# Int8 cross attention: scores made once from whole-number keys, key scales multiplied in on the way to SBUF

**Profiler page.** How to read it: one execution, slowest core, us unless ns; L and a number is a source line. 1 busy time by engine, 2 the same in 40 slices (tenths; PEclk the granted TensorE clock), 3 DMA queues, 4 the chain that set the end, 5 groups by cost and what they waited for, 6 DMA issues and landing times. The chain is left out here.

```text
span 2522.5 us, 31207 instructions
## 1 busy us (share of the span) xinstructions
PE 2260.2 (90%) x11472; PEld 1543.8 (61%) x11472; DVE 1773.8 (70%) x3387; ACT 1212.1 (48%) x1981; POOL 547.0 (22%) x391
## 2 busy tenths in 40 slices
PE   3689999999999999896996988888878779899998
PEld 3566666666666665475773455545555347677776
DVE  7759876877777778777996866766667753644444
ACT  5743566666666566533331124566767853211111
POOL 6400133333333333450000014222141300000000
PEclk9899999999999999998997999999999989899999
DMA  4231101000010100014444000000000023656661
GB/s 152 105 157 42 38 17 30 12 27 30 9 30 16 31 9 13 1 42 163 171 176 192 1 22 10 1 10 1 10 1 1 22 113 109 230 207 233 221 235 66
DMA packets 47623, 186.42 MB, mean 74 GB/s; under 512 B 6064, under 2 KB 10928, under 8 KB 37232
## 3 DMA queue, kind: packets, MB, share of 16 engines
q1 hardware_dynamic: 47472, 184.43, 20.2%
HBM read 174.71 MB, written 9.70 MB: 73 GB/s over the span
## 5 line engine op out<-in xcount | busy, mean ns | idle before, releaser
L411 PE MATMUL wide_a<-wide_w,ctxT 128*128 128x256 f32 (+1 forms) x2048 | 438.2, 367 | 2.3 <-POOL wide_eps L380 2.3
L411 PEld LDWEIGHTS wide_a<-wide_w,ctxT 128*128 128x128 f32 x2048 | 368.8, 191 | 76.8 <-issue 35.7
L393 POOL TENSOR_TENSOR wide_sums<-wide_sums,wide_s 128x512 f32<-128x512 f32 x224 | 301.7, 1347 | 462.0 <-ACT wide_s L541 448.8
L436 PE MATMUL wide_scores<-wide_q,wide_keysT 128*128 128x512 f32 x512 | 239.9, 606 | 12.6 <-ACT wide_s L537 12.6
L446 PE MATMUL wide_o<-wide_s,wide_values 128*128 128x512 f32 x512 | 232.3, 597 | 3.5 <-ACT wide_s L541 3.5
L537 ACT COPY wide_s<-wide_scores 128x512 f32<-128x512 f32 x256 | 148.6, 586 | 175.9 <-PE wide_scores L436 165.4
L1813 DVE TENSOR_REDUCE int_peaks<-int_a 128x1 f32<-128x1024 f32 x128 | 156.1, 1222 | 92.3 <-PE int_a L1536 91.1
L1536 PE MATMUL int_a<-int_keys,int_qrows 96*128 96x512 bf16 x512 | 150.9, 391 | 58.7 <-DVE int_peaks L1813 32.4
L436 PEld LDWEIGHTS wide_scores<-wide_q,wide_keysT 128*128 128x128 f32 x512 | 88.3, 190 | 149.1 <-ACT wide_s L537 87.8
L1688 ACT ACTIVATE int_prob<-int_a,int_shift,int_qscale 128x1024 uint8<-128x1024 f32 x128 | 155.6, 1217 | 49.5 <-PE int_a L1536 49.3
L599 DVE TENSOR_TENSOR wide_top<-wide_top,wide_s 128x512 f32<-128x512 f32 x240 | 165.8, 691 | 15.2 <-ACT wide_s L537 9.4
(11 more groups left out here) (424 smaller groups left out, 4221.8 us busy)
## 6 DMA issues: line engine op xcount, KB each, us to landing
moe_gate_up<-hbm_m_gu SPq DMA_DIRECT2D x34, 1408.0 KB, 6.2
moe_down<-hbm_m_down_a SPq DMA_DIRECT2D x34, 512.0 KB, 6.9
causal_wqkv<-hbm_wqkv SPq DMA_DIRECT2D x8, 1536.0 KB, 6.6
ctxT<-hbm_ctxT SPq DMA_DIRECT2D x4, 2048.0 KB, 15.9
ctxT<-hbm_wproj SPq DMA_DIRECT2D x8, 1024.0 KB, 7.9
ctxT_again<-hbm_ctxT SPq DMA_DIRECT2D x4, 2048.0 KB, 21.0
wide_unit<-hbm_ffn_units SPq DMA_DIRECT2D x27, 256.0 KB, 2.6
ffn_early<-wide_unit SPq DMA_DIRECT2D x27, 256.0 KB, 2.0
```

What stands on the lines that cost most here:

```text
L393: ins = pool.tensor_tensor(sums[0][:, :], before, part[:, j, :], ALU.add)
L411: mm = pe.matmul(a[h][:, j, cols], ctxT[:, kc, t * P:(t + 1) * P], w[g % 2][:, kc, cols], start=(kc == 0), stop=(kc == KC - 1))
L436: pe.matmul(sp_[j % 2][:, :], keysT[:, j, :], q[:, :], start=True, stop=True).then_inc(s_s, 1)
```

**Old kernel.**

| | us |
|---|---|
| time, median of 3 (2527.4 to 2530.53) | 2529.54 |
| span of the profiled execution | 2522.5 |
| TensorE busy over the span | 2260.2 (90%) |
| VectorE busy over the span | 1773.8 (70%) |
| ScalarE busy over the span | 1212.1 (48%) |
| first and last exponential of the stage start at | 1555.8 and 2039.6 |

**Task.**

```python
def _L1_xattn_ref(x, cond, Wq, bq, Wkv, bkv, Wp, bp):
    def _fq_sym(x, axis):
        s = jnp.max(jnp.abs(x), axis=axis, keepdims=True) / 127.0
        s = jnp.maximum(s, 1e-08)
        q = jnp.clip(jnp.round(x / s), -127.0, 127.0) * s
        return x + jax.lax.stop_gradient(q - x)
    ...
    q = _fq_sym(q, axis=-1)      # a scale for each token and head
    k = _fq_sym(k, axis=-1)      # a scale for each context token and head
    v = _fq_sym(v, axis=2)       # a scale for each column
    attn = jnp.einsum('bhqd,bhkd->bhqk', q, k)
    attn = jax.nn.softmax(attn.astype(jnp.float32), axis=-1)
    attn = _fq_unsigned(attn, axis=-1)
    out = jnp.einsum('bhqk,bhkd->bhqd', attn, v)
    out = jnp.transpose(out, (0, 2, 1, 3)).reshape(B, N, C)
    return out @ Wp + bp
```

**Patch.** Keys are kept as whole numbers in bf16, and a group's four heads stand in one 128-row tile, 32 rows a head. Their scales are turned as well, written to DRAM, and read back as rows that are the same in all 128 partitions, half a head (2048 tokens) at a time, in three buffers. Scores are made once; one VectorE instruction multiplies a piece of 1024 by its row of scales, writes it to SBUF (three buffers of 2048) and finds its maximum; ScalarE takes the exponential from SBUF, 2048 at a time. The split into three parts is gone from ScalarE and GpSimd. All casts of turned probabilities go to ScalarE, but for a quarter of them in the last group. One rounding pass each of keys and values is dropped.

```diff
-        keys = st.sb("keys", [P, HC, SC], BF16)
+        keys = [st.sb(f"keys{i}", [P, SC], BF16) for i in range(2)]
-        rest = [st.sb(f"rest{i}", [P, DM]) for i in range(KD)]
+        whole = [st.sb(f"whole{i}", [P, DM], BF16) for i in range(KD)]
+        rows = [st.sb(f"rows{i}", [P, SC // 2]) for i in range(3)]
+        kept = [st.sb(f"kept{i}", [P, SC // 2]) for i in range(3)]
-        parts = [st.sb(f"parts{i}", [P, 4, HC, 3, HD], BF16) for i in range(NS)]
...
         def cast_on_vector(h, j):
-            return j % (2 if h // HC + 1 == CC else 4) == 0
+            return h // HC + 1 == CC and j % 4 == 0
...
+                def store_scales(c, n):
+                    g = c * NS + n
+                    evacuated(sp, ("key turned", c, n))
+                    sp.dma_start(scale_dram[c, n].rearrange("h t p -> (h t) p"), scale_rows[g % 2][:, :]).then_inc(s_stored[g % 2], 16)
+
+                def load_rows(h, half):
...
+                    src = scale_dram[c, half * (NS // 2):(half + 1) * (NS // 2), h % HC, :, :].rearrange("n t p -> n (t p)")
+                    sp.dma_start(rows[r % 3][:, :].rearrange("p (n x) -> p n x", n=NS // 2), src.partition_broadcast(P)).then_inc(s_rows[r % 3], 16)
...
-                        mm = pe.matmul(wide[n % 2][:, z * 512:(z + 1) * 512], qrows[0:3 * HD, h, t * P:(t + 1) * P],
-                                       keys[0:3 * HD, h % HC, j * 512:(j + 1) * 512], start=True, stop=True)
+                        mm = pe.matmul(wide[n % 2][:, z * 512:(z + 1) * 512], qrows[i * HD:(i + 1) * HD, c, t * P:(t + 1) * P],
+                                       keys[c % 2][i * HD:(i + 1) * HD, j * 512:(j + 1) * 512], start=True, stop=True)
...
-                def exponential(u, p):
+                def exponential(u, half):
...
-                    act.activation(prob[u % 4][:, p * 1024:(p + 1) * 1024], wide[n % 2][:, :], ACT.Exp,
+                    act.activation(prob[u % 4][:, half * (SC // 2):(half + 1) * (SC // 2)], kept[(2 * u + half) % 3][:, :], ACT.Exp,
...
-                    link(dve.tensor_scalar(k, k, -127.0, ROUND_INT, ALU.max, ALU.add))
-                    dve.scalar_tensor_tensor(out=in_blocks, in0=in_blocks, scalar=ROUND_INT, in1=spread(stat[:, 1, :]),
-                                             op0=ALU.subtract, op1=ALU.mult).then_inc(s_kf, 1)
+                    dve.tensor_scalar(whole[n % KD][:, :], k, ROUND_INT, ROUND_INT, ALU.add, ALU.subtract).then_inc(s_kw, 1)
...
-                    dve.tensor_reduce(peaks[u % 2][:, p:p + 1], wide[n % 2][:, :], AX.X, ALU.max).then_inc(s_ad, 1)
+                    dve.tensor_tensor_reduce(out=kept[k % 3][:, cols], in0=wide[n % 2][:, :], in1=rows[r % 3][:, cols], scale=1.0,
+                                             scalar=-3.0e38, op0=ALU.mult, op1=ALU.max, accum_out=peaks[u % 2][:, p:p + 1]).then_inc(s_ad, 1)
...
     for u in range(nu * cc):
-        for p in range(ns // 2):
-            order.append(("second", u, p))
+        for p in range(half):
+            if p % 2 == 0:
+                order.append(("exponential", u, p // 2))
             order += at[u * ns + 2 * p]
-            if u + 2 < nu * cc:
-                order.append(("first", u + 2, p))
+            if u + 1 < nu * cc:
+                order.append(("score", u + 1, p))
+                if u % 2 == 0 and p % 2:
+                    h, z = divmod(u + 3 + p // 2, 2)
+                    if h < heads:
+                        order.append(("rows", h, z))
             order += at[u * ns + 2 * p + 1]
             if u >= 2:
-                order += values_steps((u - 2) * ns // 2 + p)
+                order += values_steps((u - 2) * half + p)
```

More of the change, by code:

```diff
@@ L1297, in int8_cross_attention_stage, with part, scale_part, spread_part @@
         xq = a[2:4]
-        o, r = vp[:, 0:TOK], vp[:, TOK:]
-        def pairs(m):
-            return b[m % 2][:, 0:512].bitcast(U8).rearrange("p (n z) -> p n z", z=2)
+        def part(e):
+            return b[e % 2][:, 0:512]
+        def scale_part(e):
+            return b[e % 2][0:4 * HC, 512:512 + 2 * P].bitcast(F32)
+        def spread_part(e):
+            return b[e % 2][:, 0:2 * TOK].bitcast(F32)
+        def fold_part(e):
+            return b[e % 2][:, 2 * TOK:4 * TOK].bitcast(F32)
+        def pairs(e):
+            return part(e).bitcast(U8).rearrange("p (n z) -> p n z", z=2)
         def query(u):
@@ L1306, in cast_on_vector @@
         def cast_on_vector(h, j):
-            return j % (2 if h // HC + 1 == CC else 4) == 0
+            return h // HC + 1 == CC and j % 4 == 0
         order = int8_order(HC, CC, NS)
-        use_a, use_b, done_a, done_b = {}, {}, {}, {}
+        TURNS = ("turn", "key turned", "value turned", "query turned", "finish")
+        use_a, use_b, done_b = {}, {}, {}
         for step in order:
-            what, _, i = step
-            if what in ("first", "second"):
+            if step[0] == "score":
@@ L1314, in int8_cross_attention_stage @@
                 use_a[step] = len(use_a)
-            if what in ("turn", "key turned", "value turned", "query turned"):
+            if step[0] in TURNS:
                 use_b[step] = len(use_b)
-        tiles = [(s[0], s[1], s[2] // 4) for s in order if s[0] == "key product" and s[2] % 4 == 0 or s[0] == "value product" and s[1] >= 1 and s[2] % 4 == 0
-                 or s[0] == "finish"]
-        counts = {"a act": 0, "a dve": 0, "b act": 0, "b dve": 0}
+        tiles = [(s[0], s[1], s[2] // 4) for s in order if s[0] == "key product" and s[2] % 4 == 0 or s[0] == "value product" and s[1] >= 1 and s[2] % 4 == 0]
@@ L1320, in int8_cross_attention_stage @@
+        counts = {"act": 0, "dve": 0}
         for step in order:
             what, x, i = step
[L1322 to L1338, removed]
+            if what in TURNS:
+                who = "dve" if what == "turn" and cast_on_vector(x, i) or what == "query turned" and i % 2 or what == "finish" else "act"
+                counts[who] += 2 if what == "key turned" else 1
+                done_b[use_b[step]] = (who, counts[who])
@@ new lines, in int8_cross_attention_stage @@
+        names = ("a_done a_dve exp b_done b_act b_dve v_int k_whole k_scale peak scale "
+                 "dve v_done v_copied summed sums_copied fold k_done k_kept "
+                 "eps var std normed x_turned xT_act xT_dve q_done q_kept q_rounded projected value_scale values_pool pool")
+        (s_a, s_ad, s_exp, s_b, s_ba, s_bd, s_vq, s_kw, s_ks, s_pk, s_sc,
+         s_dve, s_vm, s_vc, s_sum, s_sumc, s_fold, s_kd, s_kk,
+         s_eps, s_var, s_std, s_norm, s_xt, s_xa, s_xd, s_qm, s_qk, s_qr, s_xo, s_vs, s_vp, s_pool) = (st.sem(n) for n in names.split())
@@ L1340, in int8_cross_attention_stage, with exponentials, evacuated @@
         s_wq, s_wp = st.sem("wq_loaded"), st.sem("wp_loaded")
+        s_stored = [st.sem(f"scales_stored{i}") for i in range(2)]
+        s_rows = [st.sem(f"rows_loaded{i}") for i in range(3)]
         wp = wq
         bp = kf[0]
-        def exponentials(h):
-            return done_a[use_a["second", 2 * h + 1, NP - 1]][1]
+        def exponentials(u, half):
+            return 2 * u + half + 1
+        def evacuated(engine, step):
+            who, seen = done_b[use_b[step]]
+            engine.wait_ge(s_ba if who == "act" else s_bd, seen)
@@ L1359, in load_values @@
                     sp.dma_start(vbias[:, :], A["x_bv"][c]).then_inc(s_wv, 16)
+                def store_scales(c, n):
[3 more added lines that the diff above has]
+                def load_rows(h, half):
+                    r = 2 * h + half
+                    c = h // HC
+                    for i in range(2):
+                        sp.wait_ge(s_stored[i], 16 * (c * NS // 2 + NS // 4 * (half + 1)))
+                    if r >= 3:
+                        ph, phalf = divmod(r - 3, 2)
+                        sp.wait_ge(s_ad, use_a["score", 2 * ph + 1, 2 * phalf + 1] + 1)
+                    src = scale_dram[c, half * (NS // 2):(half + 1) * (NS // 2), h % HC, :, :].rearrange("n t p -> n (t p)")
+                    sp.dma_start(rows[r % 3][:, :].rearrange("p (n x) -> p n x", n=NS // 2), src.partition_broadcast(P)).then_inc(s_rows[r % 3], 16)
@@ L1361, in _ @@
                 sp.dma_start(wq, A["x_wq"]).then_inc(s_wq, 16)
                 sp.dma_start(bq, A["x_bq"]).then_inc(s_wq, 16)
[L1363 to L1369, removed]
+                for step in order:
+                    what, x, i = step
+                    if what == "key turned":
+                        store_scales(x, i)
+                    elif what == "rows":
+                        load_rows(x, i)
+                    elif what == "key kept" and i == NS - 1 and x + 1 < CC:
+                        load_keys(x + 1)
+                    elif what == "value kept" and i == NS - 1 and x + 1 < CC:
+                        load_values(x + 1)
+                    elif what == "value turned" and x == CC - 1 and i == NS - 1:
```

(120 more changed lines are left out.)

157 lines of the change are left out of this document (60 added, 97 removed).

**Forecast.** No engine was full in the first three groups, TensorE closest; ScalarE and VectorE set the last. Three groups saving 90 us and the last perhaps 10 made 95 to 100 us: 2433 us, between 2398 and 2490.

**Effect.** Change in run time: -4.2%.

The kernel takes 2422.28 us in place of 2528.47 (medians of the same comparison); the ratio is 0.9584 with a 95% interval of 0.957 to 0.9597, a gain of 106 us. The profiled executions span 2522.5 and 2420.4 us, and their traces place 102 us of it.

The account below looks back on a forecast made before the run.

Parts of the forecast that it names:

- The sum: Whole kernel: three groups save 90 us and the last perhaps 10, in all 95 to 100 us, giving 2433 us.
- busy at 85% as now: First three groups: TensorE, at 87 us of work, keeps its busy share, so a group takes 102 us, 30 less.
- The matmul terms: TensorE per group: 64 fewer score matmuls save 18 us, key transposes from 128 to 32 about 7; scale transposes return some 2.
- The casts: First three groups: eight casts of turned probabilities leave VectorE (10 us) and go to ScalarE (8 us).
- The multiplication with its maximum: VectorE: 32 maxima a group become multiplications with a maximum, at 1.3 us against 1.22.
- The way to a slower kernel: Multiplication with maximum at half rate, 2.45 us: VectorE holds some 115 us a group, about 2560 us; slower 0.11.
- The double exponential: ScalarE: even at 2.4 us for each, ScalarE stays below 75 us a group.
- The last group: Set by ScalarE and VectorE; fewer vector casts and no double hold on PSUM save perhaps 10 us.
- The terms for VectorE and ScalarE: Last group: these two engines set it; fewer vector casts and no double PSUM hold save perhaps 10 us.
- Before the first unit: Start of the stage: the split's chain goes, a store and load of scale rows come in; counted as zero.
- The row loads: Loads of scale rows, 1 MB each, have more than 10 us each and should hide.

**Why the prediction was right in the total and wrong in how TensorE gets there.**

The main cause: in the first three groups the change takes work out of the queues of TensorE, VectorE and ScalarE at once, and most of TensorE's waits for the other two end. There 93 of the 102 us lie that the traces show; TensorE's busy time fell by 41 us and its idle time by 52. Putting the VectorE casts, a second issue of each score matmul and the long key path (four times the transposes, four more ScalarE copies a tile) back into the new kernel brought these groups from 315.9 to 395.2 us, 79 of the 93, though scores still passed PSUM once. Singly, the casts put back cost 34 us there and the score matmuls 32; the key path was run only together with them.

One part stays open. In the old kernel the score matmuls waited 40 us in these groups for a PSUM piece that VectorE (20.7) or ScalarE (19.7) still held. With the work put back they waited for none, and TensorE was busy 66 us more and idle only 13 us more than in the new kernel. So beside the old work the end of these waits, with all else that was not put back, is worth the 14 us that did not come back; what it is worth beside the lighter lists was not run. Not put back are the second pass through PSUM, the GpSimd chain of the split, the rounding passes, the single key buffer and the old order of steps. Shorter exponentials in the old kernel, which cut ScalarE's part of the waits from 19.7 to 3.9 us, saved 8 us of the three groups.

Single reliefs in the old kernel do not add up to the gain. Taking three quarters of the first-pass score columns out of it alone saved 7 us of the three groups, shorter exponentials alone 8, the casts moved alone 15. Each engine works through its list in order, and much of what one gets rid of it spends waiting for the next: with 8 us of matmul work less, the second group was only 3 us shorter and TensorE idle 5 us longer. (The granted clock was 0.96 there in place of 0.98, so part of the difference may be the clock's.)

Point by point:

- The sum, some 95 to 100 us and 2433 us, came out at 106 us and 2422, inside the range of 2398 to 2490. Of it, 90 us were expected of the three groups; they gave 93. The groups were taken as 132 us before and 102 after; on average they were 136 and 105.
- That is luck in part, as two errors cancel. The prediction scaled TensorE's work to 110 us a group, took 23 off, and kept TensorE "busy at 85% as now". The second group had 118.9 us before and 103.0 after, a fall of 16, and TensorE is busy 96% of it; at 85%, 103.0 us would have made a group of 121 us and a gain of 18. The step that failed is the constant share. The prediction itself read the gaps as score matmuls waiting for a piece that ScalarE or VectorE still held, and then kept them, though the change also relieves these engines; idle time fell from 20.7 to 3.9 us. The matmul terms were about right by rows: the score group went from 36.7 us of busy time in this group to 19.4, the key transposes from 9.8 to 3.1, with 2.2 for the scales. But other rows grew by 2 us, and records of different groups overlap, so that these 22 us were only 16 in the engine's busy time.
- The casts were booked as 10 us of VectorE time on an engine that was not full, and so as no gain of their own. Put back alone, they cost 11 us a group on average: in the second group the next turn of the probabilities waited 4.4 us for the cast's place in VectorE's queue. These waits were there before as well, 16.5 of TensorE's 65 idle us in the three groups, and the prediction's reading of the gaps left them out.
- VectorE was to come to 78 us a group and came to 78.3 in the second. ScalarE was to fall from 88 to below 75; there it fell from 93.9 to 79.4, a miss on an engine that was busy 74% of that group.
- The multiplication with its maximum was put at 1.3 us; it takes 1.221 and 0.083 for the accumulator. The way to a slower kernel, twice the time, did not come; its 2560 us rests on gaps that the prediction does not size. The Trainium skill, in "Vector Engine (DVE) Microarchitecture Reference", section "Points that are easy to get wrong", says that one layout of two-source VectorE instructions runs at half rate when both sources lie in SBUF and neither is bf16. Here one source is PSUM, and 1024 fp32 columns in 1.221 us show no such halving; a form with both in SBUF was not run.
- The double exponential was bounded by 2.4 us; it takes 2.097.
- The last group was to save 10 us and saved 4. The terms for VectorE and ScalarE were right in direction (57.9 to 52.3 and 66.9 to 60.9 us busy), but the prediction left TensorE's clock out: it was granted 0.96 there before and 0.51 after, mostly the lower level of 1.2 GHz. With the score matmuls issued twice in this group, too, and the old share of casts, it stayed at 0.50 and the group took 13.5 us longer than with those casts alone. A score matmul's row took 611 ns in the last group after, against 382 in the second. What the lower clock alone costs the group was not measured.
- Before the first unit nothing was counted; the first exponential came 8.5 us earlier. VectorE waits 5.5 us there for the first scale rows, and the start is earlier even so.
- The row loads, 8.3 us each in the median, were to hide, and nearly do: in the whole stage VectorE waits 6.5 us for them, 5.5 of it before the first unit.

These lines of the waits from 1520 to 1560 us in the kernel after (engine, line, what it waited for, us, times, longest) show that start-up wait of VectorE, beside the one of ScalarE for the first maximum:

```profile
ACT int_prob L1680 <- DVE int_shift L1811: 10.3, 1, 10.3
...
DVE int_kept L1806 <- DMA int_rows<-key_scales: 5.5, 1, 5.5
```

**What to carry to other kernels.**

Where three engines work in order on shared buffers and none is full, do not carry an engine's busy share from before to after: ask which of its gaps are waits for work that the change also removes. In such a stage a single relief may show less than half of its worth, as the casts did here (15 us alone, 34 beside the rest), so judge an edit by taking it out of the finished version as well as by putting it into the old one. An engine that is busy 70% of the time can still hold up the others when another waits in its queue: with the casts put back VectorE was busy 87 of 120 us, and the group was 13 us longer. So give evictions that free a buffer to the engine that comes to them soonest.

**What the runs showed of the hardware.**

A bf16 score matmul of 512 columns takes 382 ns with 32 rows, and took 383 with 96 in the kernel before, at a granted clock of 0.98 in both groups: here the 64 rows left out gave nothing back. The Trainium skill says the same in "TensorE: Matmul & The Clock Gate", section "Why this matters for your kernels": one matmul with 32 rows takes as long as one with 128. The trace agrees for 32 against 96.

TensorE's clock stood at its lower level in a stretch that TensorE nearly filled. In the last group of the run with the work put back, with scores of 32 rows issued twice, TensorE was busy 82.4 of 88.7 us and was granted 0.50; in the kernel before, with scores of 96 rows and nearly as many issues (112 recorded against 108), it was busy 56.3 of 76.1 us and was granted 0.96. With the old kernel's first-pass score matmuls cut to a quarter of their columns, still of 96 rows, it was busy 62.6 of 79.3 us and was granted 0.68. The second half of the last group with the work put back, in the view of busy time by stretch:

```profile
1980.00:2030.60 50.60, 49.27 (x259) 17.32 (x258) 36.36 (x64) 30.43 (x29) 0.00 (x0) 0.50 0.30 52
```

The Trainium skill, in the same page's section "What's actually happening", ties the granted clock to how busy TensorE has lately been. The measurement does not follow that here: 97% busy, and the lower level. What sets the two kernels' clocks apart was not tested by itself.
